# Staging the gathered q rows in three groups of 14 and storing the x rows in seven parts

### What is the reference?

```python
q = (x @ Wq.T + bq).reshape(N, HEAD_DIM, HEADS) * scaling
k = (x @ Wk.T + bk).reshape(N, HEAD_DIM, HEADS)
v = (x @ Wv.T + bv).reshape(N, HEAD_DIM, HEADS)
s = einsum('edh,edh->eh', q[row], k[col])          # row = src, col = dst of each edge
e = exp(s - segment_max(s, row)[row])
attn = e / segment_sum(e, row)[row]
out = segment_sum(attn[:, None, :] * v[col], row)
return layernorm(x + out.reshape(N, -1) @ Wo.T + bo)
```

### What was edited?

The q tiles are gathered into 42 slots in the part of the one-hot buffer that lies behind the x rows, in three groups of 14. A group is stored in one transfer when its 14 gathers have landed, and its starts are cast in one operation, which stands halfway through the gathers of the next group. The x rows are stored in seven parts of 14 tiles, each issued ahead of a group's q store. GpSimd no longer waits for the stores of the k and v rows before the q gathers.

```diff
-QR = 2 * R
+QG = 14
+QR = 3 * QG
...
-        qg = kv_st[:, :, :].rearrange("p r w -> p (r w)").rearrange("p (r w) -> p r w", r=QR)
+        qg = hots[:, 2 * TILES * D:2 * TILES * D + 2 * QR * QW].bitcast(F32).rearrange("p (r w) -> p r w", w=QW)
...
-        qg_in, qg_out = ([sem(f"{x}{j}") for j in range(QR)] for x in ("qg_in", "qg_out"))
+        qg_in, qg_out = ([sem(f"{x}{g}") for g in range(QR // QG)] for x in ("qg_in", "qg_out"))
...
                 sp.wait_ge(x_got, 16 * TILES)
-                sp.dma_start(x_perm.rearrange("(t p) d -> p t d", p=P), x_all).then_inc(x_out, 16)
-
-                def store_q(t, j, turn):
-                    sp.wait_ge(qg_in[j], 16 * turn + 16)
-                    sp.dma_start(q_perm[bass.ds(t * P, P), :], qg[:, j, 0:D]).then_inc(qg_out[j], 16)
-
-                with sp.Fori(0, TILES // QR) as i:
-                    for j in range(QR):
-                        store_q(i * QR + j, j, i)
-                for t in range(TILES // QR * QR, TILES):
-                    store_q(t, t % QR, TILES // QR)
-                sp.wait_ge(x_out, 16)
+                for g in range(TILES // QG):
+                    sp.dma_start(x_perm[g * QG * P:(g + 1) * QG * P, :].rearrange("(t p) d -> p t d", p=P),
+                                 x_all[:, g * QG:(g + 1) * QG, :]).then_inc(x_out, 16)
+                    u = g % 3 * QG
+                    sp.wait_ge(qg_in[g % 3], 16 * QG * (g // 3 + 1))
+                    sp.dma_start(q_perm[g * QG * P:(g + 1) * QG * P, :].rearrange("(t p) d -> p t d", p=P),
+                                 qg[:, u:u + QG, 0:D]).then_inc(qg_out[g % 3], 16)
+                sp.wait_ge(x_out, 16 * (TILES // QG))
...
                 for j in range(R):
                     pool.wait_ge(q_out[j], 16 * len(range(j, TILES, R)))
-                    pool.wait_ge(kv_out[j], 16 * len(range(j, TILES, R)))
                 pool.wait_ge(starts_out, 16)
-                def take_starts(u):
-
-                    most = min(R, TILES - u)
-                    for t in range(u, u + most):
-                        pool.wait_ge(qg_in[t % QR], 16 * (t // QR) + 16)
-                    pool.tensor_copy(start_f[:, u:u + most].unsqueeze(2), qg[:, u % QR:u % QR + most, D:QW].bitcast(I32)).then_inc(start_taken, 1)
+                def take_starts(g):
+
+                    pool.wait_ge(qg_in[g % 3], 16 * QG * (g // 3 + 1))
+                    u = g % 3 * QG
+                    pool.tensor_copy(start_f[:, g * QG:(g + 1) * QG].unsqueeze(2), qg[:, u:u + QG, D:QW].bitcast(I32)).then_inc(start_taken, 1)
 
                 for t in range(TILES):
-                    if t >= QR:
-                        pool.wait_ge(qg_out[t % QR], 16 * (t // QR))
-                        pool.wait_ge(start_taken, (t - QR) // R + 1)
+                    g = t // QG
+                    if t % QG == QG // 2 and g > 0:
+                        take_starts(g - 1)
+                    if t % QG == 0 and g >= 3:
+                        pool.wait_ge(qg_out[g % 3], 16 * (g // 3))
+                        pool.wait_ge(start_taken, g - 2)
                     pool.indirect_dma_start(out=qg[:, t % QR, 0:QW], out_offset=None, in_=node_rows,
                                             in_offset=bass.IndirectOffsetOnAxis(ap=node_id[:, t:t + 1], axis=0),
-                                            bounds_check=NP - 1, oob_is_err=False).then_inc(qg_in[t % QR], 16)
-                    if t >= QR - 1 and t % R == R - 1:
-                        take_starts(t - QR + 1)
-                for u in range(TILES // R * R - R, TILES, R):
-                    take_starts(u)
+                                            bounds_check=NP - 1, oob_is_err=False).then_inc(qg_in[g % 3], 16)
+                take_starts(TILES // QG - 1)
```

More of the change, by code:

```diff
@@ L454, in _ @@
                     sp.wait_ge(q_out[j], 16 * len(range(j, TILES, R)))
-                for j in range(QR):
-                    sp.wait_ge(qg_out[j], 16 * len(range(j, TILES, QR)))
+                for j in range(3):
+                    sp.wait_ge(qg_out[j], 16 * len(range(j, TILES // QG, 3)))
             @block.gpsimd
```

### What does the profiler show before the change?

How to read it: one execution, slowest core, us unless ns; L and a number is a source line. 1 busy time by engine, 2 the same in 40 slices (tenths; PEclk the granted TensorE clock), 3 DMA queues, 4 the chain that set the end, 5 groups by cost and what they waited for, 6 DMA issues and landing times. The chain is left out here.

```text
span 3587.8 us, 81090 instructions
## 1 busy us (share of the span) xinstructions
PE 2401.4 (67%) x8615; PEld 1289.2 (36%) x8615; DVE 2948.3 (82%) x9616; ACT 2288.9 (64%) x9987; POOL 2196.8 (61%) x2129
## 2 busy tenths in 40 slices
PE   3997875610007777777777777777777777777787
PEld 3776643400003333333333333333333333333354
DVE  8777878980218999998998999999999989997688
ACT  0110121200008998888988888988898888887766
POOL 0000002747677777777777777777777777777455
PEclk9998986855559999999999999999999999999799
DMA  1231352676218888888888888888888888888744
GB/s 38 78 107 54 95 95 79 199 250 179 49 36 240 252 249 244 248 242 242 251 246 240 249 245 243 252 241 245 244 251 243 246 233 244 246 244 209 160 150 136
DMA packets 384358, 699.01 MB, mean 195 GB/s; under 512 B 67526, under 2 KB 253030, under 8 KB 384152
## 3 DMA queue, kind: packets, MB, share of 16 engines
q0 software_dynamic: 153088, 492.76, 49.5%
q1 hardware_dynamic: 218506, 204.47, 17.9%
q10 hardware_dynamic: 12702, 1.10, 0.7%
HBM read 619.59 MB, written 78.70 MB: 195 GB/s over the span
## 5 line engine op out<-in xcount | busy, mean ns | idle before, releaser
L935 POOL DMA_INDIRECT kv<-kv_rows,idx x1698 | 1783.9, 1051 | 548.0 <-issue 359.2
L987 ACT ACTIVATE pv<-kv,s 128x33 f32<-128x33 f32 x6792 | 1622.3, 310 | 56.5 <-ACT s L981 35.6
L1049 PE MATMUL sum_ps<-pv,ident 128*128 128x264 f32 x1698 | 619.8, 447 | 653.2 <-DVE pv L837 652.3
L797 DVE TENSOR_TENSOR prod<-kv,q 128x512 f32<-128x512 f32 x849 | 586.2, 690 | 164.9 <-DMA kv<-kv_rows,idx 153.7
L1051 PE MATMUL sum_ps<-pv,ident 128*128 128x264 f32 x1698 | 607.8, 440 | 41.4 <-ACT pv L987 21.5
L1053 PE MATMUL sum_ps<-pv,ident 128*128 128x264 f32 x1698 | 591.8, 431 | 64.6 <-DVE pv L845 57.9
L1049 PEld LDWEIGHTS sum_ps<-pv,ident 128*128 128x128 f32 x1698 | 259.1, 192 | 1012.1 <-DVE pv L837 1011.8
L804 DVE TENSOR_REDUCE s<-prod 128x16 f32<-128x512 f32 x849 | 575.6, 678 | 12.1 <-issue 0.8
L475 POOL DMA_INDIRECT hots<-in_x_rows,node_id x98 | 101.5, 1035 | 624.8 <-DVE node_id L325 595.2
L1051 PEld LDWEIGHTS sum_ps<-pv,ident 128*128 128x128 f32 x1698 | 266.9, 192 | 350.6 <-ACT pv L987 343.1
L1053 PEld LDWEIGHTS sum_ps<-pv,ident 128*128 128x128 f32 x1698 | 273.4, 192 | 307.5 <-DVE pv L845 289.7
(11 more groups left out here) (166 smaller groups left out, 2521.0 us busy)
## 6 DMA issues: line engine op xcount, KB each, us to landing
q<-q_perm SPq DMA_DIRECT2D x849, 128.0 KB, 3.4
kv<-kv_rows,idx POOLq DMA_INDIRECT x1698, 4.0
kv_rows<-kv_st SPq DMA_DIRECT2D x98, 260.0 KB, 3.1
xt_sb<-in_xT SPq DMA_DIRECT2D x98, 128.0 KB, 3.0
node_rows<-q_st SPq DMA_DIRECT2D x98, 128.0 KB, 3.4
x_perm<-hots SPq DMA_DIRECT2D x1, 12544.0 KB, 40.1
q_perm<-kv_st SPq DMA_DIRECT2D x98, 128.0 KB, 1.9
x<-x_perm SPq DMA_DIRECT2D x98, 128.0 KB, 2.0
```

What stands on the lines that cost most here:

```text
L797: dve.tensor_tensor(prod[:, :, :], kv[:, j, :, 0:D], q[:, j, :].unsqueeze(1).to_broadcast([P, G, D]), ALU.mult).then_inc(prod_made, 1)
L935: pool.indirect_dma_start(out=kv[:, j, g, :], out_offset=None, in_=kv_rows, in_offset=bass.IndirectOffsetOnAxis(ap=idx[:, j, g:g + 1], axi ...
L987: last = act.activation(pv[:, b, V * VW + at_h:V * VW + at_h + HD + 1], kv[:, j, V, D + at_h:D + at_h + HD + 1], ACT.Copy, scale=s[:, b, V ...
L1049: pe.matmul(sum_ps[b][:, 0:VW], ident[:, :], pv[:, b, g * VW:(g + 1) * VW], start=g == 0, stop=False)
```

### What were the times without the change?

| quantity | value |
|---|---|
| median of three runs | 3597.91 us (3592.3 to 3600.07) |
| the profiled execution's own time | 3589.65 us |
| its span | 3587.8 us |
| DVE busy | 2948.3 us (82%) |
| PE busy | 2401.4 us (67%) |
| ACT busy | 2288.9 us (64%) |
| POOL busy | 2196.8 us (61%) |
| DMA mean over the span | 195 GB/s |

### What did the forecast say?

GpSimd's chain of q gathers, with the block's end waiting for it, was taken to bound the stage; its end 40 us earlier, less 1.5 us for contention, gave 3559 us, range 3550 to 3569 us.

### What happened to the run time?

Run time went down by 1.2%.

The changed kernel takes 3543.35 us (median of four runs, 3541.42 to 3550.13), against 3595.11 us for the kernel before (four runs, 3580.28 to 3600.07). The medians differ by 51.8 us. The ratio of the runs is 0.9877, with a 95% interval of 0.9845 to 0.9908: faster by 1.2%, some 44 us. The predicted 40 us less the 1.5 us kept back are inside that interval, but the predicted range of 3550 to 3569 us ended 7 us above the measured median.

The account below looks back on a forecast made before the run.

Parts of the forecast that it names:

- The stall for the x store: GpSimd's q gathers: one 31.2 us wait for a q store, queued behind the 40.1 us x store, goes.
- What removes the stall: Q gathers: 42 fit before a buffer is reused, taking 55 us; only 5.7 us of x rows precede the first q store.
- The waits for the casts: Between q gathers: 22 waits of 0.86 us, 18.9 us in all; six casts at about 0.76 us net replace 23.
- The last gather: End of GpSimd's q gathers: issued at 728.9 + 127.8 + 4.6 = 861.3 us.
- The end of the block: After the last gather: lands 3 us later, last store takes 7.6 us, to 871.9 us; before, about 911.9 us.
- Contention: Whole q-gather stage: 1.5 us taken off the 40 us gain.
- way to no gain: Q gathers: saturated DMA engines make each of four reuses wait some 11 us, 44 us in all; 3603 us; within 0.2%: 0.05.

### Why was the prediction right about the cause and too small in size?

**The stall for the x store: right.** The prediction said that one wait of 31.2 us would go, in which GpSimd could not gather into a slot because the slot's store stood behind the 40 us x store in SyncE's queue. In the kernel before, on GpSimd's timeline:

```profile
739.98 0.48 POOL L488 CAST start_f<-kv_st 128x4 f32<-128x4 int32 x1 [0.62 <-DMA kv_st<-node_rows,node_id]
771.66 1.01 POOL L494 DMA_INDIRECT kv_st<-node_rows,node_id  x1 [31.20 <-DMA q_perm<-kv_st]
```

After the change GpSimd waits for no store at all. The main cause of the gain is that this wait is gone: it is 31.2 of the 47.7 us by which the stage, from the first q gather to the next block, became shorter. With only the x store of the kernel before cut into seven parts, the next block already started 26.7 us earlier.

**What removes the stall: only half right.** The prediction gave two reasons, more slots and a shorter transfer ahead of the first q store. In the changed kernel the first is enough. With the x rows in one transfer again and the three groups kept, the stage took the same 142.3 us: the first q store landed at 782.3 us, and its slots were wanted at 785.8 us. Cutting up the x rows in the kernel with eight slots also does it nearly alone, with 3.2 us of waits left. Either change makes the other needless for this term, so their gains must not be added.

**The waits for the casts: right that they go, wrong in the price of the casts that stay.** In the kernel before, the first gather behind a cast wants the very slots that this cast reads, and waits 0.86 us for it, 22 times:

```profile
905.76 1.01 POOL L494 DMA_INDIRECT kv_st<-node_rows,node_id  x1 [0.86 <-POOL start_f L488]
```

With twelve slots, so that the cast lay four gathers ahead of the reuse, the idle time behind nearly every cast was 0.16 us, and the next block started 13 us earlier than with eight slots and the x rows in parts, where these waits had stayed at 19.7 us in all. For the six casts that stay between the gathers the prediction set 0.76 us each, 4.6 us in all, which is a cast with such a wait behind it in place of a plain issue. The idle time behind them is only 0.17 us, so they cost some 1.3 us. Against that, the prediction took the median of the gathers, 0.999 us, for all 98; their mean was 1.02 us before and 1.03 us after, some 3 us more in the sum. The last gather ended at 860.35 us; predicted were 861.3 us with the 0.3 us to a next gather. That these agree is luck: two errors of some 3 us cancel.

**The end of the block: wrong.** The prediction counted 3 us until the last gather lands, 7.6 us for the last store and, without naming it, the 7 us that lay between the last landing and the next block before the change, as if that time would follow the store again: together about 17.6 us from the last gather to the memset with which the next block begins. Measured were 10.4 us, against 10.8 us before: 1.9 us until the last gather landed, 6.7 us for the last store and 1.9 us from its landing to the memset. The 7 us were no cost that follows the last store; they were the rest of GpSimd's drain, which takes 8.3 us from its last cast on in both kernels and ends after SyncE's waits. The store of 14 tiles lands after 6.7 us where a single tile takes 1.9 us, but that growth ran beside the drain. How far shows a kernel with the seventh part of the x rows moved behind the last q store, so that SyncE was through 5.0 us later: GpSimd's drain was unchanged and the next block started 3.7 us later, as SyncE now ended the block. The step accounts for 7 of the 8.1 us by which the next block started earlier than the 40 us forecast; the earlier last gather is the other.

**Contention: a little overestimated.** 1.5 us were kept back; all 98 gathers together took 1.0 us more than before. The DMA engines were indeed 85 to 95% busy between 750 and 850 us, in these rows of stretches of 20 us (busy us and instructions by engine, then granted clock, DMA share and GB/s):

```profile
750.00:770.00 20.00, 3.94 (x16) 3.14 (x16) 19.34 (x31) 2.39 (x4) 15.87 (x16) 0.50 0.85 283
...
790.00:810.00 20.00, 0.00 (x0) 0.00 (x0) 11.60 (x18) 0.00 (x0) 15.57 (x17) 0.50 0.95 329
```

The prediction's way to no gain, DMA engines so full that each of four reuses of a group of slots waits 11 us for its store, did not come about: no gather waited for a store. The stores did land later, after 8.1 us in the median, but a group of slots is left alone for two groups of gathers, some 37 us.

**The base of the sum.** The forecast gain of 38.5 us (40 us less 1.5 us) was taken off the median of 3597.91 us, while the rows came from an execution of 3589.65 us. The runs of before spread from 3579 to 3607 us, so the absolute time was known no better than some 10 us. The work behind this block, the same in every kernel here, took from 2663.7 to 2670.6 us in five profiled executions, and 2690.7 us in the sixth, on another chip. Of the 15.7 us between 3559 and 3543.35 us, some 9.6 us are the stage's own error (the next block started 48.1 us earlier, not 38.5 us), and some 6 us are spread. The measured ratio of 0.9877, a smaller gain than that of the medians, would give 3553.7 us on the base of 3597.91 us, inside the predicted range of 3550 to 3569 us.

The Trainium skill, "DMA: Bandwidth & Descriptors", section "Queues, rings and completion order", says that on each DMA engine the descriptors of a queue are consumed in ring order, and that an engine takes turns between the queues that have work. The traces agree: with the x store whole, the first q store behind it landed only after 30.2 us, while the gathers, which are on another queue, landed after 5.8 us in the median and 7.4 us at most.

The Trainium skill, "Perfetto Trace Analysis", section "Sequencer-only Instruction (DRAIN, etc)", says that the time shown for a drain is its execution, without the wait for semaphores ahead of it. The runs fit that: when the seventh part of the x rows was stored last, SyncE's wait ended 5.0 us later and its drain stayed at 13 ns. GpSimd's drain stayed at 8312 ns, so it did not wait for that transfer either. What GpSimd's drain does in that time no run here shows.

### What carries over to other kernels?

When a block ends, look at each engine's drain and not only at the last transfer: here GpSimd's drain of 8.3 us, which ended last, set the end, and the longer last store on SyncE's queue cost only what reached beyond it. A small wait that comes back every few instructions, here 0.86 us 22 times, can be a buffer one step too short for its own reader, and shows as a wait of an engine for itself. If two parts of a change remove the same wait, each alone shows what it is worth; here either would have done for the stall.

### What did the runs show of the hardware?

GpSimd's drain at the end of this block, behind the indirect gathers and the last cast, took 8.29 to 8.31 us in all six profiled kernels, with a large store under way beside it (the changed kernel) or only a small one (the kernel before); VectorE's at the same place took 1.33 us and ScalarE's 0.15 us. The blocks of the kernel before that have no indirect transfer of GpSimd show no such time: at line 1062 its drain took 0.04 us, and at line 652 6.72 us, beside a memset of 6.63 us. Behind the 98 indirect stores of the result (line 1096) it took 8.07 us and ended the kernel, at 3587.6 of 3587.8 us; behind `one_round` (line 727) it took 14.3 us, as it began 3 us before the last gather was through. So in these traces the long drains go with indirect transfers.

Indirect gathers went on being issued every 1.3 us while the DMA engines moved 387 GB/s at a share of 1.07 (750 to 770 us, with the x rows in one transfer), and only their landing became later, from 3.0 us in the median before to 5.8 us.
